# Keys stored six-fold, an output turned inside the last head, and two smaller reorderings in a one-core decoder layer

**Trace summary.** The page is one execution under the profiler, slowest core; times in us unless marked ns, Lnnn a source line. Parts: engine busy times, 40 slices in busy tenths (PEclk is TensorE's granted clock), DMA queues, the critical chain, the costliest instruction groups (busy, mean ns, idle before and its releaser), DMA issues. The chain is left out here.

```text
span 1050.4 us, 19048 instructions
## 1 busy us (share of the span) xinstructions
PE 977.9 (93%) x5842; PEld 724.0 (69%) x5842; DVE 826.3 (79%) x1338; ACT 619.9 (59%) x1066; POOL 480.7 (46%) x363
## 2 busy tenths in 40 slices
PE   5579999999999999999999999999998899988997
PEld 4467877878787787878778787878774132324876
DVE  5898979989897998999799898978765777726354
ACT  4587677585767758575775857577433166670320
POOL 1045635644563564456355446636652005552321
PEclk9899999999999999999999999999999599998999
DMA  5545444544444343445435344445103433320001
GB/s 176 183 163 164 148 141 131 159 131 129 159 151 140 122 168 123 137 147 162 132 127 170 120 140 141 168 146 196 51 1 94 115 115 100 97 76 0 1 1 41
DMA packets 44545, 127.74 MB, mean 122 GB/s; under 512 B 7424, under 2 KB 10080, under 8 KB 43360
## 3 DMA queue, kind: packets, MB, share of 16 engines
q1 hardware_dynamic: 44512, 127.32, 37.3%
HBM read 123.40 MB, written 3.80 MB: 121 GB/s over the span
## 5 line engine op out<-in xcount | busy, mean ns | idle before, releaser
L356 POOL TENSOR_TENSOR y_tmp<-y_tmp,gate 128x512 f32<-128x512 f32 x64 | 130.3, 2035 | 224.6 <-DVE y_tmp L695 224.6
L886 PE MATMUL proj_ps<-h_hi,w_hi 128*128 128x512 f32 x568 | 229.4, 404 | 0.5 <-DVE w_lo L646 0.5
L656 DVE SCALAR_TENSOR_TENSOR conv_acc<-proj_ps,conv_w,conv_acc 128x510 f32<-128x510 f32 (+2 forms) x237 | 176.8, 746 | 61.3 <-ACT conv_acc L431 37.7
L886 PE MATMUL proj_ps<-h_hi,w_lo 128*128 128x512 f32 x568 | 222.0, 391 | 0.0
L886 PE MATMUL proj_ps<-h_lo,w_hi 128*128 128x512 f32 x568 | 221.6, 390 | 0.0
L431 ACT ACTIVATE conv_acc<-proj_ps,conv_b,conv_w 128x512 f32<-128x512 f32 x79 | 61.4, 777 | 161.6 <-PE proj_ps L886 161.1
L646 DVE TENSOR_TENSOR w_lo<-w_raw,w_hi 128x512 fp32r<-128x512 f32 x144 | 136.6, 970 | 13.0 <-ACT w_hi L423 13.0
L886 PEld LDWEIGHTS proj_ps<-h_hi,w_lo 128*128 128x128 f32 x568 | 106.6, 188 | 23.9
L886 PEld LDWEIGHTS proj_ps<-h_hi,w_hi 128*128 128x128 f32 x568 | 106.7, 188 | 22.5 <-issue 1.8
L886 PEld LDWEIGHTS proj_ps<-h_lo,w_hi 128*128 128x128 f32 x568 | 106.9, 188 | 20.1
L349 POOL TENSOR_TENSOR off_mat<-off_mat,cb_off 128x512 f32<-128x512 f32 x64 | 82.9, 1296 | 61.0 <-DVE cb_off L722 61.0
(11 more groups left out here) (279 smaller groups left out, 1719.2 us busy)
## 6 DMA issues: line engine op xcount, KB each, us to landing
w_raw<-in_w_main SPq DMA_DIRECT2D x72, 512.0 KB, 3.3
m_mat<-acs_rows SPq DMA_DIRECT2D x64, 512.0 KB, 5.2
wo_raw<-in_w_out SPq DMA_DIRECT2D x32, 512.0 KB, 3.4
off_mat<-exp_acs SPq DMA_DIRECT2D x64, 256.0 KB, 4.3
w<-in_w SPq DMA_DIRECT2D x6, 1024.0 KB, 5.3
early_space<-in_ctxT SPq DMA_DIRECT2D x1, 2048.0 KB, 8.6
k_st<-k_parts_d SPq DMA_DIRECT2D x48, 32.0 KB, 4.0
q_parts_d<-q_parts SPq DMA_DIRECT2D x24, 64.0 KB, 2.0
```

The source lines that it names most:

```text
L356: nc.gpsimd.tensor_tensor(y_tmp[:, u % 2, :], y_tmp[:, u % 2, :], gate[:, u % 2, :], ALU.mult).then_inc(gated, 1)
L656: ins = nc.vector.scalar_tensor_tensor(acc[:, :, k:], src[:, :, :SEQ - k], conv_w[:, col, KC - 1 - k], acc[:, :, k:], ALU.mult, ALU.add)
L886: ins = nc.tensor.matmul(ps[:], w[:, n % WR, k, :], h[:, k, :], start=k == 0 and i == 0, stop=k == KD - 1 and i == 2)
```

**Starting point.**

- median of three runs: 1050.34 us (1048.71 to 1053.23)
- profiled execution: time, span: 1052.21 us, 1050.4 us
- granted TensorE clock, mean: 0.978
- PE busy: 977.9 us (93%)
- DVE busy: 826.3 us (79%)
- ACT busy: 619.9 us (59%)
- POOL busy: 480.7 us (46%)
- key loads (k_st<-k_parts_d): 48 issues of 32 KB, 4.0 us to landing

**Computes.**

```python
# state-space block: 128 heads of 64, 8 groups; L = exp(segsum(A * dt))
M = einsum('bcihn,bcjhn->bcijh', Ch, Bh) * L
Y_diag = einsum('bcijh,bcjhp->bcihp', M, hid_dt)
...
# cross attention: 32 heads of 16, 8 key/value heads (4 query heads share one)
scores = einsum('bhqd,bhkd->bhqk', q, k) * 16 ** -0.5
out = einsum('bhqk,bhkd->bhqd', softmax(scores), v)
x = layernorm(x + out.transpose(0, 2, 1, 3).reshape(b, 256, 512) @ Wo)
...
# feed-forward: the router sees h and one ratio of mean magnitudes
gate_scores = softmax(concat([h, text_strength / vision_strength]) @ gate_w + gate_b)
moe = sum over the two best experts of their weight * (act(h @ w1 + b1) @ w2 + b2)
```

**Modification.** Four parts. The keys are written to DRAM six-fold, in the order of the 96 rows, by six stores (each as soon as its part is there), with the columns of wk reordered to suit, and one DMA loads a head's 96 rows; the loads of gate_r, gate_b and b2 are issued before the second head's maxima instead of behind them. In the last head TensorE turns three of the four blocks of the output, and the fourth and the first output products are placed around the last normalisation. In the opening of the state-space block the first two exponentials go ahead of two weight casts on ScalarE. In the first expert's block the strengths move one place forward and the gate products are made in two halves.

```diff
-        self.k_parts_d = nc.dram_tensor("k_parts_d", [3, KVW, CT], BF16).ap()
+        self.k_parts_d = nc.dram_tensor("k_parts_d", [len(TERMS), AD, KVH, CT], BF16).ap()
...
 def load_keys(sp, early, kv):
     slot = kv % RING
-    for i, (_, kj) in enumerate(TERMS):
-        sp.dma_start(early.k_st[slot][AD * i:AD * (i + 1)], early.k_parts_d[kj, kv * AD:(kv + 1) * AD]
-                     ).then_inc(early.st_in[slot], 16)
+    sp.dma_start(early.k_st[slot][0:ROWS], early.k_parts_d[:, :, kv].rearrange("i d t -> (i d) t")
+                 ).then_inc(early.st_in[slot], 16)
...
-            sp.wait_ge(early.k_part3, NB)
-            sp.dma_start(early.k_parts_d.rearrange("j p t -> p j t"), early.k_parts[:]).then_inc(early.k_out, 16)
+            for part, done in enumerate((early.k_part1, early.k_part2, early.k_part3)):
+                sp.wait_ge(done, NB)
+                for i, (_, kj) in enumerate(TERMS):
+                    if kj == part:
+                        sp.dma_start(early.k_parts_d[i].rearrange("d v t -> (d v) t"), early.k_parts[:, part, :]
+                                     ).then_inc(early.k_out, 16)
...
             silu(0, 2, hid[:, 0, :], hid[:, 1, :])
+            exps(0, 0)
+            exps(0, 1)
             split_hi(0, 7)
             split_hi(0, 8)
-            exps(0, 0)
-            exps(0, 1)
...
-            load_maxima(1)
             sp.dma_start(gate_r[:], A["gate_r"].partition_broadcast(P)).then_inc(small_in, 16)
             sp.dma_start(gate_b[:], A["gate_b"].partition_broadcast(P)).then_inc(small_in, 16)
             sp.dma_start(b2[:], A["b2"].partition_broadcast(P)).then_inc(small_in, 16)
+            load_maxima(1)
...
-            head(KVH - 1, 1, False, False)
-            for k in range(KD):
+
+            def turned(k):
                 dve.wait_ge(aT_ready, k + 1)
-                nc.vector.tensor_copy(attnT[:, k, :], banks[k]).then_inc(aT_done, 1)
+                nc.vector.tensor_copy(attnT[:, k, :], banks[k % 2]).then_inc(aT_done, 1)
+
+            for k in range(KD - 1):
+                turned(k)
+            normalise(KVH - 1)
+            turned(KD - 1)
...
-            head(KVH - 1, 1, 3, False, False)
-            pe.wait_ge(attn_done, KVH + 1)
-            turn(attn, aT_ready, 0)
+
+            def turn_chunk(k):
+                pe.wait_ge(attn_done, 2 * k + 3)
+                if k < 2:
+                    pe.wait_ge(smax_done, 16 * KVH + 2)
+                else:
+                    pe.wait_ge(aT_done, k - 1)
+                for t in range(TT):
+                    ins = nc.tensor.transpose(banks[k % 2][:, t * P:(t + 1) * P], attn[:, t, k * P:(k + 1) * P], ident[:])
+                ins.then_inc(aT_ready, 1)
+
+            def out_product(t, k):
+                pe.wait_ge(aT_done, k + 1)
+                ins = nc.tensor.matmul(banks[2 + t], attnT[:, k, t * P:(t + 1) * P], wo[:, k, :],
+                                       start=k == 0, stop=k == KD - 1)
+                if k == KD - 1:
+                    ins.then_inc(o_ready, 1)
+
+            for n in range(8):
+                values(KVH - 1, 1, n)
+                if n < 6:
+                    scores(KVH - 1, 1, n + 2)
+                if n in (1, 3, 5):
+                    turn_chunk((n - 1) // 2)
             pe.wait_ge(wo_in, 16)
-            pe.wait_ge(aT_done, KD)
-            for t in range(TT):
+            out_product(0, 0)
+            turn_pv(KVH - 1)
+            out_product(0, 1)
+            out_product(0, 2)
+            turn_chunk(KD - 1)
+            for k in range(KD - 1):
+                out_product(1, k)
+            out_product(0, KD - 1)
+            out_product(1, KD - 1)
+            for t in range(2, TT):
                 for k in range(KD):
-                    ins = nc.tensor.matmul(banks[4 + t], attnT[:, k, t * P:(t + 1) * P], wo[:, k, :],
-                                           start=k == 0, stop=k == KD - 1)
-                ins.then_inc(o_ready, 1)
+                    out_product(t, k)
...
-            def logits():
+            def logits(half):
                 pe.wait_ge(chain, TT + 4)
                 pe.wait_ge(x2T_done, KD)
-                for t in range(TT):
+                for t in range(half * TT // 2, (half + 1) * TT // 2):
...
-                ins.then_inc(lg_ready, 1)
+                if half:
+                    ins.then_inc(lg_ready, 1)
...
-                    if e == 0 and f == 2:
+                    if e == 0 and f == 1:
                         strengths()
-                    if e == 0 and f == 3:
-                        logits()
+                    if e == 0 and f >= 2:
+                        logits(f - 2)
...
+    wk = w["L0_xattn_Wk"].reshape(D, KVH, AD).transpose(0, 2, 1).reshape(D, KVW)
+    parts["wk"], parts["wv"] = rows_k(wk), rows_k(w["L0_xattn_Wv"])
```

More of the change, by code:

```diff
@@ L1189, in _ @@
             sp.wait_ge(early.ones_set, RING)
-            sp.wait_ge(early.k_out, 16)
+            sp.wait_ge(early.k_out, 16 * len(TERMS))
             load_keys(sp, early, 0)
@@ L1477, in _ @@
                 dve.wait_ge(o_ready, t + 1)
-                link(nc.vector.tensor_tensor(x_acc[:, t, :], x_acc[:, t, :], banks[4 + t], ALU.add))
+                link(nc.vector.tensor_tensor(x_acc[:, t, :], x_acc[:, t, :], banks[2 + t], ALU.add))
                 statistics(0, t)
@@ L1561, in row_scores @@
                 if n == 0:
-                    pe.wait_ge(st_in[s], 16 * (len(TERMS) + len(Q_RUNS)) * visit)
+                    pe.wait_ge(st_in[s], 16 * (1 + len(Q_RUNS)) * visit)
                 for i in range(2):
@@ L1795 @@
     parts["ctxT"] = rows_k(w["ctx_4096"].reshape(CT, D).T)
-    parts["wk"], parts["wv"] = rows_k(w["L0_xattn_Wk"]), rows_k(w["L0_xattn_Wv"])
+    wk = w["L0_xattn_Wk"].reshape(D, KVH, AD).transpose(0, 2, 1).reshape(D, KVW)
+    parts["wk"], parts["wv"] = rows_k(wk), rows_k(w["L0_xattn_Wv"])
     parts["wo"] = rows_k(w["L0_xattn_Wo"])
```

**Forecast.** With TensorE, VectorE and ScalarE nearly full in the heads, the row products' pace was to take over from the query waits. Heads 6, output turn 3, opening 1.5, gate products 1: 11.5 us, 1050.3 to about 1039, range 1032 to 1045.5 us.

**Effect.** The kernel now needs 1.2% less time.

| | before | after |
|---|---|---|
| median (runs of this comparison) | 1051.78 us (4 runs, 1048.71 to 1055.73) | 1039.42 us (4 runs, 1039.11 to 1041.42) |
| ratio, 95% interval | | 0.9884, 0.9846 to 0.9922 |
| profiled execution: time, span | 1052.21 us, 1050.4 us | 1039.12 us, 1037.3 us |
| PE, DVE, ACT, POOL busy | 977.9, 826.3, 619.9, 480.7 us | 973.3, 827.9, 619.4, 480.5 us |
| key loads | 48 of 32 KB | 8 of 192 KB |

What follows compares the result with a forecast made beforehand.

Steps and rivals of the forecast that it cites:

- The heads: Attention heads: with one key issue queries land some 2.2 us earlier, waits vanish; 6 us including the earlier gate loads.
- nearly full: Attention heads: TensorE, VectorE and ScalarE are nearly full, yet TensorE stands 6.3 us in five waits for the query load.
- The output turn: Last head: three turns placed there and early products hide about 4 us; the turns lengthen the head; net 3 us.
- The opening: Before the first products with m_mat, where TensorE stands 5.05 us: exponentials start before two casts; 1.5 us gained.
- The gate products: First expert: gate products in halves may leave the granted clock, 0.78 behind them, at full speed; 1 us at a discount.

**Why the time came out as forecast, and where the forecast was wrong.**

Forecast: 1039 us, 1032 to 1045.5. Measured: 1039.42 us, 0.9884 of before (0.9846 to 0.9922). The total was right, in part by luck: its largest term was too large, and what it lacked was made up by the others and, in the traces, by stretches that the change does not touch.

The cause of the outcome is four gains that stand nearly side by side. The table has what each part's undoing cost against the 1039.42 us of the whole change, what it cost by the traces in the stage that it changes, and what the forecast gave it:

| part undone | time, us | cost by medians | in its own stage | forecast |
|---|---|---|---|---|
| six key issues and late gate loads | 1043.11 | 3.7 | 2.0 | 6 |
| output turned behind the last head | 1043.06 | 3.6 | 3.9 | 3 |
| exponentials behind the casts | 1041.81 | 2.4 | 1.7 | 1.5 |
| gate products in one piece | 1041.71 | 2.3 | 1.1 | 1 |
| sum | | 12.0 | 8.7 | 11.5 |

The 12.0 us answer to the 12.4 us between the medians, but that is no proof of each row: every cost is a difference between two medians of four runs, and the last two parts' runs overlap with those of the whole change (1039.11 to 1041.42 us). The traces put less into the parts' own stages. What the traces have beyond that is mostly TensorE's clock where no edit touched it: the first expert's first block ran at half clock in the kernel before, with the exponentials put back and with the gate products in one piece, and at full clock in the kernel after, which is 1.0 to 1.2 us each time. (The 3.9 us leave out 1.0 us for which the turns ran at half clock in that trace.)

**The heads: the step that failed.** The forecast said that one key issue instead of six lets the queries land 2.2 us earlier, so that the waits vanish in every head. The issue did come 2.3 us earlier, but from the fifth head's queries on the landing took 6.0 us instead of 3.6 us (medians), and the pace of a head stayed at 14.1 us (14.3 us before). What held it is a 1 MB expert load issued just ahead: with that load put behind the queries, and nothing else changed, the landing took 3.5 us, the wait vanished, a head took 13.0 us and the kernel 1035.99 us, 3.4 us less than the whole change. With the six issues put back instead, the landing took 3.7 us again: what they had cost in issuing came back in landing. The forecast counted the issues in front of the queries and left out the bytes in front of them. It also called TensorE, VectorE and ScalarE nearly full in these heads; in the trace before they were busy for 92, 76 and 65% there, which changes none of its terms.

The Trainium skill's page "DMA: Bandwidth & Descriptors", section "Queues, rings and completion order", states that on each DMA engine the descriptors of one issuer's queue are consumed in the order in which they stand in the ring. The traces agree: the same key load landed in 5.9 us behind the expert load and in 3.0 us ahead of it.

**The heads: what did come.** The gain sits in the queries of the fourth head, the first that have to wait for a free slot, and no expert load is issued ahead of them. There two savings cover one wait: the earlier gate loads and the single key issue. With the six issues put back and the gate loads left early, the kernel took 1039.94 us, 0.5 us more, and the row products waited 0.6 us; with both undone, 1043.11 us, and they waited 1.9 us again. So the six-fold store with its single load, the first thing the change is named by, is worth about half a microsecond as it stands, less than the runs scatter, and more of this wait goes by three small loads that were issued earlier. The 3.7 us are more than the wait: the trace with both undone also lost about 1.3 us at the fifth head, where TensorE's granted clock was 0.50 for a stretch; no other trace has that there, and whether its other runs did so is not known.

**The output turn: right.** The forecast was 4 us hidden and 1 us lost in the last head. The traces show 4.7 and 0.7 us, and undoing it alone cost 3.6 us. A further idea, that the denser products also keep TensorE's clock up in the expert block behind it, fell: with the turn inside the head that block ran at full clock in two traced kernels and at half in four.

**The opening: right.** The wait before the first products with m_mat fell from 5.05 to 2.86 us, and returned with the old order. The cast that stood in front waited 1.5 us for a projection. The forecast was 1.5 us; putting the old order back cost 2.4 us by the medians and 1.7 us by the traces up to the attention's start. The 3.6 us by which the attention starts earlier in the two traces of before and after are more than that, because a row load that the change does not touch landed later in the trace before; over the eight traces the wait for it ran from 0 to 2.1 us.

**The gate products: right.** The forecast was 1 us from a clock that stays up behind shorter pieces. Sixteen products of only three columns in one piece left the block behind them at a granted clock of 0.67; in halves it was 1.00. Putting them back in one piece cost 2.3 us by the medians, of which the trace shows 1.1 us there.

Open: the gate loads were not undone alone, the expert load was not moved with the six issues in place, why the first block's clock falls in some traces is not known, and the strengths' move one place forward was not tried by itself. In the trace after, TensorE waits 1.0 us for the magnitudes there; in the traces of the changed kernel with a slow first block that wait is hidden.

**What to carry to other kernels.**

Before cutting the issues in front of a late load, list the bytes in front of it on the same queue. An issue that looks like overhead may only be filling the time in which a larger transfer drains, and then the order of the transfers is the thing to change, which here was worth 3.4 us on top of the single issue, where the single issue was worth 0.5 us. A part that is undone alone can look worthless (0.5 us) because another part covers the same wait; only undoing both brought back the whole wait of 1.9 us. And before a cost of one or two microseconds is put down to an edit, look where in the trace it lies: here such a difference also came from TensorE's clock in stretches that the edit did not touch.

**What the runs showed of the hardware.**

A block's granted clock can differ between kernels that run the same instructions ahead of it. In the first expert's first block, whose products follow some 5 us in which TensorE was busy for about half the time (2.51 of 5.50 us, 2.48 of 5.50 us), the windows show half the full clock in the kernel with the expert load moved behind the queries, and full clock in the one with six key issues and late gate loads. The window before the block and the block itself, first kernel, then second:

```profile
946.00:951.50 5.50, 2.51 (x17) 1.64 (x16) 3.49 (x8) 1.46 (x4) 0.78 (x1) 0.90 0.00 0
951.50:957.00 5.50, 5.48 (x14) 4.35 (x15) 3.91 (x4) 0.60 (x2) 5.00 (x4) 0.50 0.02 4
```

```profile
955.50:961.00 5.50, 2.48 (x18) 1.71 (x16) 3.56 (x8) 1.52 (x4) 0.85 (x2) 1.00 0.00 0
961.00:964.00 3.00, 2.98 (x12) 2.07 (x12) 3.00 (x4) 0.53 (x2) 3.00 (x3) 1.00 0.01 3
```

The cost is the difference between some 5.2 and 4.0 us up to the next products, since the full-clock block then waits for VectorE; with six key issues alone, where only the first part of the block was at half clock, it was 4.2 us. The Trainium skill's page "TensorE: Matmul & The Clock Gate", Part 1, states that the point at which the clock rises varies from run to run of one kernel. These traces, of kernels that differ only elsewhere, show such a variation in whether it falls: two at full clock against four at half. A single trace does not settle what such a block costs.
